# Feed-forward phase: a second product from f32r parts, two feature blocks behind the first, with the next chunk's attention output and norm laid between

**Profile.** The page is one execution under the profiler, slowest core; times in us unless marked ns, Lnnn a source line. Parts: engine busy times, 40 slices in busy tenths (PEclk is TensorE's granted clock), DMA queues, the critical chain, the costliest instruction groups (busy, mean ns, idle before and its releaser), DMA issues. The chain is left out here.

```text
span 4629.3 us, 97547 instructions
## 1 busy us (share of the span) xinstructions
PE 4328.7 (94%) x34769; PEld 3246.9 (70%) x34769; DVE 2744.5 (59%) x7505; ACT 2682.1 (58%) x3823; POOL 2605.7 (56%) x2388
## 2 busy tenths in 40 slices
PE   7886999999999999999999996999999996999998
PEld 6765888888888888888888884555555552444443
DVE  5554878887888878887888785222222214554453
ACT  4444989998999989998999894111111111222221
POOL 5564989898888989898988884000000001222220
PEclk9998999999999999999999997999999997999999
DMA  5779787877778887878787774101111003000000
GB/s 206 250 234 311 253 267 257 272 252 265 250 271 267 295 278 254 273 248 273 252 272 255 269 251 147 28 18 27 27 27 27 9 9 141 19 27 18 27 18 18
DMA packets 267046, 794.69 MB, mean 172 GB/s; under 512 B 85921, under 2 KB 135601, under 8 KB 191281
## 3 DMA queue, kind: packets, MB, share of 16 engines
q1 hardware_dynamic: 265520, 776.55, 50.6%
q10 hardware_dynamic: 1152, 12.98, 0.7%
HBM read 698.87 MB, written 90.58 MB: 171 GB/s over the span
## 5 line engine op out<-in xcount | busy, mean ns | idle before, releaser
L688 DVE CUSTOM_DVE_ANT_0 b_scores<-b_s_bank,b_scores 128x512 f32<-128x512 f32 x2048 | 1410.9, 689 | 499.7 <-PE b_s_bank L855 415.5
L677 POOL TENSOR_TENSOR b_low<-b_probs 128x512 f16<-128x512 f32 x1536 | 1568.5, 1042 | 128.8 <-ACT b_probs L769 98.1
L769 ACT ACTIVATE b_probs<-b_t_bank 128x512 f32<-128x512 f32 x2048 | 1213.1, 593 | 240.5 <-PE b_t_bank L849 211.5
L762 ACT ACTIVATE b_scores<-b_scores,b_shift 128x1024 f32<-128x1024 f32 x1024 | 1168.9, 1142 | 20.2 <-DVE b_lifted L693 20.2
L849 PE MATMUL b_t_bank<-b_ident,b_scores 128*128 128x128 f32 x6144 | 1003.7, 272 | 0.0
L847 PE MATMUL b_s_bank<-b_kst,b_qst 128*128 128x512 f32 x2046 | 992.6, 485 | 11.0 <-DMA b_mask_add<-mask_add 6.1
L835 PE MATMUL b_o_bank<-b_vh,b_probs 128*128 128x99 bf16 x8192 | 891.7, 208 | 31.1 <-POOL b_low L677 31.0
L849 PEld LDWEIGHTS b_t_bank<-b_ident,b_scores 128*128 128x128 f32 x6144 | 796.1, 140 | 143.6 <-issue 0.9
L836 PE MATMUL b_o_bank<-b_vh,b_low 128*128 128x66 bf16 x8192 | 863.3, 194 | 0.0
L835 PEld LDWEIGHTS b_o_bank<-b_vh,b_probs 128*128 128x128 bf16 x8192 | 711.2, 98 | 39.0 <-POOL b_low L677 39.0
L668 POOL TENSOR_TENSOR b_scores<-b_scores,b_mask_add 128x512 f32<-128x512 f32 x512 | 596.9, 1166 | 173.9 <-DMA b_scores<-in_fside 153.4
(11 more groups left out here) (204 smaller groups left out, 4298.3 us busy)
## 6 DMA issues: line engine op xcount, KB each, us to landing
b_scores<-in_fside SPq DMA_DIRECT2D x512, 1024.0 KB, 5.6
b_qst<-q SPq DMA_DIRECT2D x128, 256.0 KB, 8.3
b_kst<-k SPq DMA_DIRECT2D x128, 256.0 KB, 8.9
q<-a_parts SPq DMA_DIRECT2D x32, 512.0 KB, 5.1
k<-a_parts SPq DMA_DIRECT2D x32, 512.0 KB, 9.8
v<-a_v_out ACTq DMA_DIRECT2D x8, 1584.0 KB, 5.2
b_vh<-v SPq DMA_DIRECT2D x32, 396.0 KB, 12.5
a_x_in<-in_x SPq DMA_DIRECT2D x8, 1024.0 KB, 5.8
```

Of the source, the lines that this page charges most:

```text
L677: pool.tensor_tensor(low[t % 2][:, c, :], probs[t % 2][:, c, :], top[t % 2][:, c, :], ALU.subtract).then_inc(pool_low, 1)
L688: dve.tensor_tensor_reduce(scores[w][:, cols], s_bank[c % SB][:, :], scores[w][:, cols], -1.0, 3.0e38, ALU.add, ALU.min, chunk_min[w % 2][ ...
L762: act.activation(scores[w][:, cols], scores[w][:, cols], ACT.Exp, bias=shift[w][:, 0:1], scale=-1.0).then_inc(exp_done, 1)
L769: act.activation(probs[w % 2][:, c, :], t_bank[c][:, :], ACT.Copy).then_inc(copied, 1)
```

**Timings so far.**

| | before |
|---|---|
| median of the timed runs | 4631.6 us (4626.6 to 4636.22) |
| the profiled execution's own time | 4631.13 us |
| its span in the profile | 4629.3 us |
| mean granted TensorE clock | 0.974 |
| TensorE busy in the span | 4328.7 us (94%) |
| VectorE, ScalarE, GpSimd busy | 2744.5, 2682.1, 2605.7 us |
| first TensorE work of the feed-forward phase | at 2833.64 us |
| first TensorE work of the adapter phase | at 3869.64 us |

**Computes.**

```python
# ctx: attention result, (B, S, D); D = 512, d_ff = 2048; x: the modulated rows
def _gelu2(x):
    return x * jax.nn.sigmoid(1.702 * x)
...
x = x + (ctx @ Wo + bo)
h = _ln(x) * g2 + beta2
ff = _gelu2(h @ W1 + b1) @ W2 + b2
return x + ff
```

**Patch.** The second product now takes `ff` as two f32r parts and W2 as two f32r parts and sums three passes (top by top, top by low, low by top). It runs block by block, two blocks (`LAG`) behind the first product, into four banks that stay open over all 16 blocks; three blocks of `ff` are held. ScalarE makes the top part of each `ff` block, GpSimd the low part. W2 is split in the first chunk, a quarter at a time, by ScalarE and GpSimd. The next chunk's transposes of the attention result come after blocks 4 and 5, its product with Wo after blocks 6 to 9 (into the transposition banks), its norm on VectorE after block 10, and its transposes of h between the last two second products. The loops over the chunks are written out instead of being hardware loops. Two row buffers take turns for x, x1 and x2; the attention input and h share one tile.

```diff
+    LAG = 2
+    HELD = LAG + 1
+    CTX_AT = 4
+    WO_AT = 6
+    NORM_AT = 10
...
-        w1 = sb("c_w1", [P, 2, KD, FF], F32R)
-        w2 = sb("c_w2", [P, KF, D])
+        w1_top = sb("c_w1_top", [P, KD, FF], F32R)
+        with nc.sbuf_tensor("c_w1_raw", [P, KD, FF], F32) as w1_raw:
+            pass
+        w1_low = sb("c_w1_low", [P, KD, FF], F32R)
+        w2_top = sb("c_w2_top", [P, KF, D], F32R)
+        with nc.sbuf_tensor("c_w2_raw", [P, KF, D], F32) as w2_raw:
+            pass
+        w2_low = sb("c_w2_low", [P, KF, D], F32R)
...
-        ff = sb("c_ff", [P, KF, CH])
+        ff = sb("c_ff", [P, HELD, 2, CH], F32R)
...
         @block.gpsimd
...
+            def lower_w2(g):
+                pool.wait_ge(w_top_ready, KD + g + 1)
+                pool.tensor_tensor(quarter(w2_low, g), quarter(w2_raw, g), quarter(w2_top, g), ALU.subtract
+                                   ).then_inc(w2_low_ready, 1)
+
+            def lower(i):
+                pool.wait_ge(ff_top_ready, i + 1)
+                pool.tensor_tensor(ff[:, i % HELD, 1, :], sig[:, i % 2, :], ff[:, i % HELD, 0, :], ALU.subtract
+                                   ).then_inc(ff_low_ready, 1)
+
+            add_bo(0)
+            for n in range(N):
+                for f in range(KF):
+                    if n == 0 and f < KD:
+                        lower_w2(f)
+                    lower(n * KF + f)
+                    if n == 0 and f < NS:
+                        add_b2(0, f)
+                    if n + 1 < N:
+                        if f == WO_AT - 2:
+                            add_bo(n + 1)
+                        if NORM_AT < f <= NORM_AT + NS:
+                            add_b2(n + 1, f - NORM_AT - 1)
...
         @block.vector
...
+            def make_ff(i):
+                f = i % KF
+                dve.wait_ge(sig_ready, i + 1)
+                dve.scalar_tensor_tensor(out=sig[:, f % 2, :], in0=f_bank[f % 2][:, :], scalar=column(cols, "b1", f),
+                                         in1=sig[:, f % 2, :], op0=ALU.add, op1=ALU.mult).then_inc(ff_made, 1)
...
+            for n in range(N):
                 for f in range(KF):
...
+                    make_ff(n * KF + f)
+                    if n + 1 < N:
+                        if WO_AT <= f < WO_AT + NS:
+                            first_residual(n + 1, f - WO_AT)
+                        if f == NORM_AT:
+                            norm.rows(dve, n + 1, h, rows[(n + 1) % 2])
+                if n + 1 < N:
+                    lower_hT(n + 1)
+                second_residual(n)
...
         @block.scalar
...
+            def features(n, f):
+                i = n * KF + f
+                act.wait_ge(first_done, i + 1)
+                if f >= 2:
+                    act.wait_ge(ff_low_ready, i - 1)
+                else:
+                    act.wait_ge(hT_low_ready, n * KD + 3 + f)
+                act.activation(sig[:, f % 2, :], f_bank[f % 2][:, :], ACT.Sigmoid, bias=b1_sig[:, f:f + 1],
+                               scale=1.702).then_inc(sig_ready, 1)
+                if i >= HELD:
+                    act.wait_ge(second_done, (i - HELD + 1) * NS)
+                act.wait_ge(ff_made, i + 1)
+                act.activation(ff[:, i % HELD, 0, :], sig[:, f % 2, :], ACT.Copy).then_inc(ff_top_ready, 1)
...
         @block.tensor
...
+            def second_product(n, f):
+                i = n * KF + f
+                if n == 0 and f % QUARTER == 0:
+                    pe.wait_ge(w2_low_ready, f // QUARTER + 1)
+                pe.wait_ge(ff_low_ready, i + 1)
+                for s in range(NS):
+                    if f == 0 and n:
+                        pe.wait_ge(x2_ready, (n - 1) * NS + s + 1)
+                    rows_s = slice(s * P, (s + 1) * P)
+                    for m, (fp, wp) in enumerate(((0, 0), (0, 1), (1, 0))):
+                        last = pe.matmul(y_bank[s][:, :], ff[:, i % HELD, fp, rows_s], w2[wp][:, f, :],
+                                         start=(f == 0 and m == 0), stop=(f == KF - 1 and m == 2))
+                    last.then_inc(second_done, 1)
...
+            for n in range(N):
                 for f in range(KF):
...
+                    first_product(n, f)
+                    if f >= LAG:
+                        second_product(n, f - LAG)
+                    if n + 1 < N:
+                        if f in (CTX_AT, CTX_AT + 1):
+                            for k in range(2):
+                                turn_ctx(n + 1, (f - CTX_AT) * 2 + k)
+                        if WO_AT <= f < WO_AT + NS:
+                            attention_out(n + 1, f - WO_AT)
+                for f in range(KF - LAG, KF):
+                    if n + 1 < N:
+                        for k in range(2):
+                            turn_h(n + 1, (f - KF + LAG) * 2 + k)
+                    second_product(n, f)
```

More of the change, by code:

```diff
@@ L941, in feed_forward_phase @@
         wo = sb("c_wo", [P, KD, D])
-        w1 = sb("c_w1", [P, 2, KD, FF], F32R)
-        w2 = sb("c_w2", [P, KF, D])
-        ctx_in = sb("c_ctx_in", [P, NS, D])
[L945 to L950, removed]
+        w1_top = sb("c_w1_top", [P, KD, FF], F32R)
[6 more added lines that the diff above has]
+        w2_low = sb("c_w2_low", [P, KF, D], F32R)
+        w1, w2 = (w1_top, w1_low), (w2_top, w2_low)
+        ctx_in = sb("c_ctx_in", [P, NS, D])
+        h = ctx_in
+        rows = [sb(f"c_rows{i}", [P, NS, D]) for i in range(2)]
+        ctxT = sb("c_ctxT", [P, KD, CH])
         hT = sb("c_hT", [P, 2, KD, CH], F32R)
         sig = sb("c_sig", [P, 2, CH])
-        ff = sb("c_ff", [P, KF, CH])
+        ff = sb("c_ff", [P, HELD, 2, CH], F32R)
         t_bank = [ctx.enter_context(nc.psum_tensor(f"c_t_bank{i}", [P, BANK], F32)) for i in range(2)]
@@ L957, in feed_forward_phase @@
         norm = Norm(sb, sem, "c_norm")
[L959 to L963, removed]
+        params_in, wo_in = sem("c_params_in"), sem("c_wo_in")
+        w1_in, w2_in = [sem(f"c_w1_in{i}") for i in range(2)], sem("c_w2_in")
+        w_top_ready, w1_low_ready, w2_low_ready = sem("c_w_top_ready"), sem("c_w1_low_ready"), sem("c_w2_low_ready")
         zeroed, ident_ready, b1_ready = sem("c_zeroed"), sem("c_ident_ready"), sem("c_b1_ready")
-        ctx_loaded, xada_loaded, x2_stored = sem("c_ctx_loaded"), sem("c_xada_loaded"), sem("c_x2_stored")
+        ctx_loaded, x2_stored = sem("c_ctx_loaded"), sem("c_x2_stored")
+        xada_loaded = [sem(f"c_xada_loaded{i}") for i in range(2)]
         ctx_turned, ctxT_ready = sem("c_ctx_turned"), sem("c_ctxT_ready")
[L967 to L972, removed]
+        bias_added, wo_done, x1_ready = sem("c_bias_added"), sem("c_wo_done"), sem("c_x1_ready")
+        h_turned, h_copied, hT_low_ready = sem("c_h_turned"), sem("c_h_copied"), sem("c_hT_low_ready")
+        first_done, sig_ready, ff_made = sem("c_first_done"), sem("c_sig_ready"), sem("c_ff_made")
+        ff_top_ready, ff_low_ready = sem("c_ff_top_ready"), sem("c_ff_low_ready")
+        second_done, x2_ready = sem("c_second_done"), sem("c_x2_ready")
+        QUARTER = KF // KD
+        quarter = lambda w, g: w[:, g * QUARTER:(g + 1) * QUARTER, :]
         block = ctx.enter_context(nc.Block())
@@ L977, in _, with load_ctx @@
         def _(sp):
-            def load_ctx(b, c):
+            def load_ctx(n):
                 for s in range(NS):
-                    sp.dma_start(ctx_in[:, s, :].rearrange("p (h d) -> p h d", h=H), ctx_tiles[b, c, s]
+                    sp.dma_start(ctx_in[:, s, :].rearrange("p (h d) -> p h d", h=H), ctx_tiles[n // NC, n % NC, s]
                                  ).then_inc(ctx_loaded, 16)
             def load_xada(n):
-                sp.dma_start(xada[:, :, :], xada_tiles[n]).then_inc(xada_loaded, 16)
+                sp.dma_start(rows[n % 2][:, :, :], xada_tiles[n]).then_inc(xada_loaded[n % 2], 16)
             def store_x2(n):
                 wait_apart(sp, x2_ready, n * NS + NS, sp_gate)
-                sp.dma_start(x2_tiles[n], x2[:, :, :]).then_inc(x2_stored, 16)
-            sp.sem_inc(x2_stored, 16)
+                sp.dma_start(x2_tiles[n], rows[n % 2][:, :, :]).then_inc(x2_stored, 16)
             sp.dma_start(cols[:, :], io["cols"]).then_inc(params_in, 16)
-            load_ctx(0, 0)
+            load_ctx(0)
             sp.dma_start(wo[:, :, :], io["Wo"].rearrange("(k p) n -> p k n", p=P)).then_inc(wo_in, 16)
@@ L997, in _ @@
                              ).then_inc(params_in, 16)
[L998 to L1022, removed]
+            for i in range(2):
+                ks = slice(i * (KD // 2), (i + 1) * (KD // 2))
+                sp.dma_start(w1_raw[:, ks, :], io["W1"].rearrange("(k p) n -> p k n", p=P)[:, ks, :]
+                             ).then_inc(w1_in[i], 16)
+            sp.dma_start(w2_raw[:, :, :], io["W2"].rearrange("(k p) n -> p k n", p=P)).then_inc(w2_in, 16)
+            load_xada(1)
+            for n in range(N):
+                if n + 1 < N:
```

(213 more changed lines are left out.)

**Predicted.** TensorE was taken to set the end of the feed-forward phase: 7 × 106 + 87 + 9 + 2 = 840 us replace 972 us, 132 us less, 4500 us. The forecast given was 4498 us, between 4477 and 4530 us.

**Effect.** Run time went down by 3.3%.

| | before | after |
|---|---|---|
| median of the timed runs | 4631.83 us (4626.6 to 4636.22, 4 runs) | 4480.14 us (4476.82 to 4483.57, 4 runs) |
| span of the profiled execution | 4629.3 us | 4476.9 us |
| ratio of the times, 95% interval | | 0.9673 (0.9656 to 0.969) |

The change saves 151.7 us. Laying the two profiled spans side by side shows where: each row is a stretch of the span, bounded by TensorE's first or last work in it.

The account below looks back on a forecast made before the run.

Parts of the forecast that it names:

- Three f32r passes are shorter than one f32 product: Second product: 192 f32r products replace 64 f32 ones, 43.5 us a chunk instead of 55.1 us.
- The pauses go under other blocks' products: Feed-forward chunk: waits around the transposes go under other blocks' products, leaving an estimated 5 us; a chunk takes 106 us.
- a first product of 46 instead of 43.5 us: First product of a chunk: 43.5 us instead of 46, since its first block no longer starts after a pause.
- GpSimd's splitting of W2 holds TensorE up for 9 us in chunk 0: Chunk 0: four blocks take some 8.3 us each on GpSimd against 5.4, so TensorE waits about 9 us.
- The start of the first product stays where it is: Preparation ahead of the first block: the prediction's sum has no term for a change there.
- The work added elsewhere is hidden by the lag of two blocks: ScalarE and GpSimd, about 1.4 us each per 5.4 us block; the 3.5 us chain fits inside the lag.
- that way of ending slower: Lag hides nothing: 128 blocks each show their 3.5 us chain, 446 us more, about 4945 us; slower has chance 0.03.
- the sum of 840 us for the stretch: First block to last second product: 7 × 106 + 87 + 9 + 2 = 840 us replace 972 us.

**Why the prediction was right, and where its sizes were off.**

The main cause of the 151.7 us is that TensorE, which sets the end of the feed-forward phase, has less to do and no longer pauses. The stretch from the first block of the first product to the end of the last second product went from 972.4 to 823.6 us, 148.8 us of the gain. Two parts make it up, and each was undone alone on the chip. With the second product put back to plain f32, and nothing else, the kernel took 4565.5 us, 85 us more than the changed kernel's 4480.1 us. With the next chunk's attention output and norm put back between the chunks, and nothing else, it took 4544.2 us, 64 us more. Together that is 149 us. In the stretch alone the two are 89.8 and 62.6 us, together 152 of the 148.8 us, so nothing of it is left for the other edits, such as the loops written out; these were not run by themselves.

*Three f32r passes are shorter than one f32 product.* Right. The prediction took 2.72 us for twelve f32r products from the spacing of the sigmoids, so 43.5 us against 55.1 us for the second product of a chunk, 92.8 us over eight chunks. With f32 put back TensorE ran without a pause and its stretch was 89.8 us longer. The traces have 55.1 us / 64 = 0.86 us for an f32 product and 2.72 us / 12 = 0.227 us for an f32r one, a ratio of 3.8. The Trainium skill's page "FP8 and Floating Point Precision", in "TensorE Precision Notes", has a true f32 product take four passes through the array. The trace agrees roughly with that.

*The pauses go under other blocks' products.* Right in kind, and the gain was taken a little too small. The prediction left 5 us a chunk for the transposes and 14 for the product with Wo, 106 us a chunk. A middle chunk shows 104.48 us, TensorE busy in all of it, so those two take 17.4 us (104.48 less 32 times 2.72). Of these the transposes take only 3.2 us, and the product with Wo 14.3. Part of what goes away with the pauses is clock: with the attention output and norm put back at the boundary, TensorE idled 41 us longer, and its busy time also grew by 21 us, about 14 of them (an estimate) because products behind the pauses ran 0.43 us apart at a granted clock of 0.50 instead of 0.23 us apart at 1.00. The prediction had counted this loss from the kernel before, as a first product of 46 instead of 43.5 us, without naming the clock.

*GpSimd's splitting of W2 holds TensorE up for 9 us in chunk 0.* This is the term that was furthest off: TensorE waited 1.5 us. The prediction scaled a quarter of W2 from an addition of 1.39 us to four times that, 5.5 us, and charged most of the excess of the four blocks to TensorE. A quarter measured 4.6 us and the two small operations 1.3 us each, so a block took 7.1 us instead of 8.3. That is still 1.7 us over TensorE's 5.4 in each of four blocks, some 7 us in all; with two blocks of lag 1.5 us of them reached TensorE. Chunk 0 was nevertheless 5.0 us longer than a middle chunk (109.4 us): its first 6.0 us of products ran at a granted clock of 0.50, which costs some 3 us (an estimate), and the prediction had counted that chunk's first product at full speed.

*The start of the first product stays where it is.* The prediction's sum said nothing of the preparation ahead of the first block, and so missed something there: from the attention phase's last product to the first block took 58.4 us instead of 65.0. In the kernel before GpSimd added biases while VectorE normalised and made the low parts of W1; after the change it is idle there. From VectorE's first normalised row to the first block the time fell from 20.1 to 14.3 us, 5.7 of the 6.6 us. VectorE's four normalised rows went from 4.20 to 1.92 us and its four low parts from 11.03 to 8.89. With GpSimd given eight additions that nothing needs at that time, and nothing else changed, the two took 5.23 and 12.11 us and the first block came 66.2 us after the attention phase. The other 0.9 us stay open.

*The work added elsewhere is hidden by the lag of two blocks.* Right, and shown: the chain from a finished first block to the low part of `ff` is 3.6 us, and with the lag taken away TensorE waited 458.6 us for it over 128 blocks. The prediction priced that way of ending slower at 446 us of waits, 4945 us in all. The waits were sized well and the total was not: the kernel without lag took 5253.8 us, because pauses at every block also brought the mean granted clock down to 0.81, and TensorE's own work grew by 291 us, some 270 of them by the lower clock (an estimate).

So the sum of 840 us for the stretch was 16.4 us too long (823.6 measured): 5.6 us in chunk 0 (109.4 instead of 106 + 9), 9.1 us in the six middle chunks, and 1.7 us in the last chunk with its tail (87.3 instead of 87 + 2). The unforeseen 6.6 us ahead of the stretch add to it, and 3 us in the phases that the change does not touch go the other way. The time of 4480 us lies inside the range of 4477 to 4530, near its low end, and 18 us below the 4498 given.

**What to carry to other kernels.**

Where one engine sets the end of a stage, count its work and its pauses apart, and undo each alone: here the work was 85 us and the pauses, with the clock lost behind them, 64 of 152. When the chain through the other engines is shorter than the products of the blocks in between, a lag can hide it: here two blocks, 10.9 us of products, hid a chain of 3.6 us, and TensorE waited for it 1.5 us in 823.6; a lag of one block was not run. New work on the other engines is then nearly free, as long as two of them do not slow each other: in the preparation GpSimd's additions beside VectorE cost some 6 us. A pause of TensorE can cost more than its own length. Behind the pauses of 2.9 us at the boundary and of 3.6 us without the lag the products ran at the lower clock, while behind one of 1.1 us they did not; price a lost overlap with both.

**What the runs showed of the hardware.**

- Short pauses at every block kept TensorE from its full clock. With a pause of 3.6 us in each block, between products that take 5.4 us at the full clock, the granted clock averaged 0.81, and the same 3520 instructions were busy 1112.7 us instead of 822.1. Within a block the products start 0.43 us apart at first (granted clock 0.50, 1.2 GHz) and then 0.23 us apart (1.00, 2.4 GHz).
- VectorE and GpSimd slowed each other down. VectorE's normalised rows took 0.48 us each with GpSimd idle and 1.31 us beside GpSimd's additions, and its low parts of W1 2.3 us each alone and 3.35 us beside them. The additions took 1.26 us at the shortest and 1.46 us in the median, and 3.3 us beside the low parts, as long as those themselves. The Trainium skill's page "SBUF — State Buffer", in "SBUF: two separate sides", says that GpSimd and a VectorE instruction in a two-port mode or with two SBUF inputs share a port pair as an exclusive lock, held for a whole instruction. The trace shows both engines longer, as such a lock would make them, but does not show the lock itself.
